# Putting minus the maximum into the score banks: a VectorE copy in place of a one-row matmul

## The edit

In cross-attention, from the third pair on, the matmul with the ones is gone. One transfer takes the 512 values of minus the maximum into a row (four did before), a second spreads that row to 16 partitions, and a third from these to the other 112. VectorE copies the spread tile into each of the three score banks, in steps 9, 10 and 11 of the pair before, putting the queries in order as it does. The low parts of tiles 9 and 11 of every pair are made by GpSimd instead of VectorE. VectorE adds a finished sequence to the residual in the second pair of the next one instead of in the third. The first two pairs keep the old way.

```diff
+        mb = [t.rearrange("p a q c -> p (a q c)").bitcast(F32) for t in (zn_hi, zn_lo)]
+        FAN = 8
+        POOL_LO = (9, 11)
+        def by_block(bank):
+            return bank[:].rearrange("p (j c) -> p j c", j=4)
+        def by_query(rows):
+            return rows.rearrange("p (c j) -> p j c", j=4)
...
+        PLAIN = 2
+        SEED_BY = ('dve', 'dve', 'dve')
+        SEED_STEP = {0: 9, 1: 10, 2: 11}
... SyncE
+                if st is CROSS and pr.g >= PLAIN:
+                    dst = ct_hi[AUG:AUG + 1, pr.bs % 2, m_row(pr)]
+                    sp.dma_start(dst.bitcast(F32), negm[:, q, :].bitcast(F32)).then_inc(s["mrow_in"][q], 16)
+                    return
+            def spread_row(pr):
+                sp.wait_ge(s["mrow_in"][pr.hp % st.nq], rows_in(st, pr))
+                dst, first = mb[pr.g % 2], P // FAN
+                src = ct_hi[AUG:AUG + 1, pr.bs % 2, m_row(pr)].bitcast(F32).rearrange("p (o c) -> p o c", o=1).to_broadcast([1, first, W])
+                sp.dma_start(dst[0:first], src).then_inc(mb_first[pr.g % 2], 16)
+            def spread_rest(pr):
+                dst, first = mb[pr.g % 2], P // FAN
+                sp.wait_ge(mb_first[pr.g % 2], 16 * (pr.g // 2))
+                src = dst[0:first].rearrange("p (o c) -> p o c", o=1).to_broadcast([first, FAN - 1, W])
+                sp.dma_start(dst[first:P], src).then_inc(mb_in[pr.g % 2], 16)
...
                     if new:
                         load_end(sp, pr.b + 1, (pr.bs + 1) % 2)
+                    if spread:
+                        spread_row(after)
+                    if new:
                         d_rows(pr.b + 1, 0)
                         d_rows(pr.b + 1, 1)
+                    if spread:
+                        spread_rest(after)
                     if after:
                         kap_rows(after, 0)
... GpSimd
+            def low_part(pr, t):
+                s, k = S["cross"], CROSS.slot(pr.hp, t)
+                pool.wait_ge(s["exp_done"], pr.g * CT + t + 1)
+                g.tensor_tensor(out=p_lo[:, k, :], in0=p_32[:, k, :], in1=p_hi[:, k, :].bitcast(F32),
+                                op=ALU.subtract).then_inc(plo_pool, 1)
...
                         for n in range(4):
                             low_difference(pool, pr.b + 1, n)
+                    if st is CROSS:
+                        for t in POOL_LO:
+                            low_part(pr, t)
... VectorE
+            def seed_scores(pr, t):
+                dve.wait_ge(mb_in[pr.g % 2], 16 * (pr.g // 2))
+                dve.wait_ge(S["cross"]["exp_done"], pr.g * CT + t - NSB + 1)
+                v.tensor_copy(by_block(s_ps[CROSS.bank(pr.g, t)]), by_query(mb[pr.g % 2])).then_inc(seeded[t], 1)
...
+                    if st is CROSS and t in POOL_LO:
+                        return
...
+                        after = pr.next(1, last)
+                        if st is CROSS and after and after.g >= PLAIN:
+                            for n in range(NSB):
+                                if t == SEED_STEP[n] and SEED_BY[n] == "dve":
+                                    seed_scores(after, n)
                         if ahead:
                             low_part(*ahead)
...
-                        if t == 0 and pr.hp == 2 and not (isinstance(pr.b, int) and pr.b == 0):
+                        if t == 0 and pr.hp == (2 if st is SELF else 1) and not (isinstance(pr.b, int) and pr.b == 0):
                             add_batch(st, pr.b - 1)
... TensorE
-                    if t < NSB:
-
+                    if t < NSB and pr.g < PLAIN:
                         mm(dst[:], ones0[:], ct_hi[:, kp, m_row(pr)], start=True, stop=False)
+                    if t < NSB and pr.g >= PLAIN:
+                        pe.wait_ge(seeded[t], pr.g - PLAIN + 1)
...
-                    pe.wait_ge(s["plo_done"], pr.g * st.nt + t + 1)
+                    if st is CROSS and t in POOL_LO:
+                        pe.wait_ge(plo_pool, pr.g * len(POOL_LO) + POOL_LO.index(t) + 1)
+                    else:
+                        pe.wait_ge(s["plo_done"], low_count(pr, t) if st is CROSS else pr.g * st.nt + t + 1)
```

## The computation

```python
def _attention(x, cond, wq, wk, wv, wo, bo):
    q = (x @ wq).reshape(B, Sq, N_HEADS, D_HEAD)
    k = (cond @ wk).reshape(B, Sk, N_HEADS, D_HEAD)
    v = (cond @ wv).reshape(B, Sk, N_HEADS, D_HEAD)
    attn = jnp.einsum('bqhd,bkhd->bhqk', q, k) * scale
    attn = jax.nn.softmax(attn, axis=-1)
    out = jnp.einsum('bhqk,bkhd->bqhd', attn, v).reshape(B, Sq, N_HEADS * D_HEAD)
    return out @ wo + bo
h = _layernorm(x, g1, b1)
x = _attention(h, h, wq1, wk1, wv1, wo1, bo1) + x
h = _layernorm(x, g2, b2)
x = _attention(h, cond, wq2, wk2, wv2, wo2, bo2) + x
h = _layernorm(x, g3, b3)
a, gate = jnp.split(h @ w_ff1 + b_ff1, 2, axis=-1)
ff = a * jax.nn.gelu(gate, approximate=False) @ w_ff2 + b_ff2
return ff + x
```

## The kernel as it stood

| | before |
|---|---|
| median of 3 runs | 1791.46 us |
| the profiled execution: time, span | 1791.98 us, 1789.8 us |
| TensorE busy | 1768.4 us (99%) |
| VectorE busy | 1453.7 us (81%) |
| ScalarE busy | 1448.2 us (81%) |
| GpSimd busy | 441.0 us (25%) |
| TensorE's share of the chain that ended last | 92% |
| granted TensorE clock | 1.00 |

### Its profile

How to read it: one execution, slowest core, us unless ns; L and a number is a source line. 1 busy time by engine, 2 the same in 40 slices (tenths; PEclk the granted TensorE clock), 3 DMA queues, 4 the chain that set the end, 5 groups by cost and what they waited for, 6 DMA issues and landing times.

```text
span 1789.8 us, 32265 instructions
## 1 busy us (share of the span) xinstructions
PE 1768.4 (99%) x10746; PEld 1532.0 (86%) x10746; DVE 1453.7 (81%) x2907; ACT 1448.2 (81%) x3164; POOL 441.0 (25%) x487
## 2 busy tenths in 40 slices
PE   8999999999999999999999999999999999999999
PEld 7888888878888888888888888888888888888877
DVE  6777777778888888888888888888888888888864
ACT  4778888868888887888888888888888888888883
POOL 1343333312230241024102421241223022301001
PEclk9999999999999999999999999999999999999999
DMA  5000010221123213212421141114111411131110
GB/s 131 1 2 2 9 34 2 39 52 40 39 70 86 45 40 86 66 41 47 100 52 40 39 112 40 39 42 120 40 40 43 116 40 40 40 98 39 40 39 24
DMA packets 137250, 90.16 MB, mean 50 GB/s; under 512 B 100160, under 2 KB 113344, under 8 KB 137088
## 3 DMA queue, kind: packets, MB, share of 16 engines
q1 hardware_dynamic: 136672, 87.98, 22.1%
q10 hardware_dynamic: 416, 0.13, 0.0%
HBM read 11.08 MB, written 1.05 MB: 7 GB/s over the span
## 4 chain that ended last, share of the span: by engine, by line
PE 92%; DMA 2%; SPq 2%; DVE 1%; ACT 1%; issue 1%; POOL 0%; ACTq 0%; DVEq 0%; POOLq 0%
PE bank L1614 21%; PE bank L1640 11%; PE bank L1643 11%; PE bank L1641 11%; PE bank L1578 10%; PE bank L1534 6%; PE bank L1609 3%; PE bank L1367 3%; PE bank L1574 2%; PE bank L1555 2%; PE bank L1557 2%; PE bank L1556 2%; PE bank L1595 2%; DMA x_new<-wt 2%; PE bank L1596 1%; PE bank L1597 1%
## 5 line engine op out<-in xcount | busy, mean ns | idle before, releaser
L1172 DVE TENSOR_TENSOR p_lo<-p,p_hi 128x512 fp32r<-128x512 f32 (+1 forms) x960 | 688.6, 718 | 11.1 <-ACT p_hi L881 10.3
L1153 DVE TENSOR_REDUCE mxp<-bank 128x1 f32<-128x400 f32 (+1 forms) x1024 | 560.6, 569 | 143.1 <-PE bank L1578 132.1
L880 ACT ACTIVATE p<-bank 128x512 f32<-128x512 f32 x960 | 587.9, 612 | 16.9 <-PE bank L1614 14.3
L881 ACT ACTIVATE p_hi<-bank 128x512 fp32r<-128x512 f32 x960 | 596.3, 621 | 0.0
L1578 PE MATMUL bank<-ct_hi,q_hi 96*128 96x400 f32 (+1 forms) x1024 | 320.0, 353 | 2.7 <-DVE mxp L1153 2.6
L745 POOL TENSOR_TENSOR o_sum<-o_sb,o_sum 128x256 f32<-128x256 f32 x112 | 89.3, 798 | 942.2 <-ACT o_sb L847 942.2
L1640 PE MATMUL bank<-p_hi,cn_hi 128*97 128x512 f32 x768 | 312.1, 406 | 0.4 <-ACT u_sb L796 0.4
L1643 PE MATMUL bank<-p_lo,cn_hi 128*97 128x512 f32 x768 | 302.8, 394 | 0.2 <-DVE p_lo L1172 0.2
L1641 PE MATMUL bank<-p_hi,cn_lo 128*97 128x512 f32 x768 | 301.7, 393 | 0.0
L1614 PE MATMUL bank<-q_lo,a_both 128*128 128x256 f32 x832 | 234.0, 281 | 0.0
L1614 PE MATMUL bank<-q_hi,x_new 128*128 128x256 f32 x832 | 233.8, 281 | 0.0
(11 more groups left out here) (153 smaller groups left out, 2830.2 us busy)
## 6 DMA issues: line engine op xcount, KB each, us to landing
x_new<-wt SPq DMA_DIRECT2D x128, 112.0 KB, 2.2
a_both<-wt SPq DMA_DIRECT2D x128, 112.0 KB, 2.2
x_new<-wt SPq DMA_DIRECT2D x128, 96.0 KB, 2.1
a_both<-wt SPq DMA_DIRECT2D x128, 96.0 KB, 2.1
x_new<-raw SPq DMA_DIRECT2D x16, 384.0 KB, 5.2
a_both<-raw SPq DMA_DIRECT2D x16, 384.0 KB, 4.5
craw<-in_ctx SPq DMA_DIRECT2D x8, 576.0 KB
q_hi<-negm SPq DMA_DIRECT2D x256, 0.5 KB, 2.0
```

The source lines that it names most:

```text
L880: nc.scalar.activation(p_32[0:kr, k, :], s_ps[bank][0:kr, :], ACT.Exp, scale=SCALE)
L881: nc.scalar.activation(p_hi[0:kr, k, :], s_ps[bank][0:kr, :], ACT.Exp, scale=SCALE).then_inc(s["exp_done"], 1)
L1153: v.tensor_reduce(mxp[:, k, n // 4, n % 4:n % 4 + 1], mx[n % len(mx)][:, 0:MXW[n % 4]], AX.X, ALU.max).then_inc(s["mx_read"], 1)
L1172: v.tensor_tensor(out=p_lo[0:kr, k, :], in0=p_32[0:kr, k, :], in1=p_hi[0:kr, k, :].bitcast(F32), op=ALU.subtract).then_inc(s["plo_done"], 1)
```

## Timing with the edit

Change in run time: +4.6%.

The changed kernel takes 1874.04 us (median of 4 runs, 1871.67 to 1876.56) against 1791.64 us before: 1.0463 times as long, 95% interval 1.0445 to 1.0482. It is 82 us slower.

A forecast was written before the change was run, and what follows sets the result against it. TensorE was taken to bound the kernel: 1791 us, less 43 for removed matmuls, plus 9 for VectorE's surplus and 15 for GpSimd's lateness, gave 1772; some 5 us of overlap made it 1767 us, range 1752 to 1783.

The forecast's parts named there:

- TensorE bounds the kernel, and the matmuls taken out are worth 0.23 us each, 43 us in all: Cross pairs: TensorE busy 175.4 of 176.7 us; three matmuls fewer in each of 62 pairs save 0.69 us a pair.
- the sum without any wait: Whole kernel: with the matmuls removed and nothing else waiting, the time would be 1748 us.
- The transfers that spread the row are not waited for: Cross pairs: three transfers start near the pair's beginning, wanted some 15 us later in step 9; no wait expected.
- A copy takes 0.65 us: VectorE's three 128x512 copies a pair: 0.65 us each, estimated from its 0.68 us subtraction.
- VectorE's surplus in steps 9 to 12: VectorE about 7 us of work, TensorE about 6; mostly absorbed, 0.1 to 0.2 us a pair, some 9 us allowed.
- GpSimd comes late in the sixth and seventh pair of a sequence: 15 us: Low part of tile 9 late: TensorE waits about 1.5 us in sixth pair, 0.7 in seventh; 15 us over seven sequences.
- VectorE is slowed beside GpSimd: VectorE's subtraction took 1.06 us instead of 0.68 beside a running GpSimd; one reason for the some 9 us allowed.
- The strongest way to the other side: VectorE, nearly full in steps 8 to 12, delays TensorE 0.8 us every pair; 1812 us with GpSimd stalls; slower 0.05.

## Looking back

### Why the prediction was wrong

The prediction was 1767 us, faster by 1.3%; the kernel takes 1874 us, slower by 4.6%. The main cause is that VectorE's copy of minus the maximum into a score bank reads every fourth value and so takes 1.07 us, three times a pair, in the steps where TensorE has no slack over VectorE. With copies that read in order (0.68 us each) the kernel takes 1814 us, 60 us less; with copies of 0.26 us (an eighth of the columns, the rest of the bank keeping what it held, and VectorE making all low parts) it takes 1751 us. The second cause is GpSimd: with its two subtractions a pair, and the addition to the residual a pair earlier, as the only parts of the change, the kernel takes 1823 us, 33 us more than before.

Step by step:

- *TensorE bounds the kernel, and the matmuls taken out are worth 0.23 us each, 43 us in all.* Right. With short copies the pair went from 21.46 to 20.77 us, 0.69 us less, and the kernel to 1751 us where the sum without any wait gave 1748. (The pair was put at 22.1 us: the 176.7 us taken for eight pairs hold 8.2 of them. The shares of the engines don't change by it.)
- *The transfers that spread the row are not waited for.* Right for the change: VectorE's copies waited for none of them, and with short copies TensorE's waits for transfers of score weights came to 3.6 us in all (6.4 before). When the row came over in four transfers instead of one, these waits were 17 to 18 us, with single ones of 2 to 3 us in the last pair of a sequence.
- *A copy takes 0.65 us, judged by a subtraction of the same shape (0.68 us).* This term was mis-sized, and it decided the outcome. The figure holds for a copy that reads in order (0.684 us measured). The one in the change reads fp32 values 16 bytes apart and takes 1.07 us. The Trainium skill, "SBUF — State Buffer", section "Specifications (TRN2)", says that SBUF is read in lines of 16 bytes and that full bandwidth needs at least two hits on each line; a read of every fourth fp32 value never hits a line twice in a row, and the two durations agree with it.
- *VectorE's surplus in steps 9 to 12 (of the 13 tiles of a pair) is mostly absorbed, 0.1 to 0.2 us a pair.* Right for the copy that was assumed, wrong for the one in the kernel. With copies of 0.68 us, the second to fourth pair of a sequence took 4.57 us from tile 9 to 12, 0.03 us more than with copies of 0.26 us; with the strided ones they took 5.73 us. With the strided copies and no subtraction on GpSimd the kernel took 1859 us, 109 us more than with short copies: 1.8 us for each of 62 pairs, against 2.4 us that the three copies were longer (3 times 1.07 less 0.26). Nor is there slack for the two subtractions as well: with in-order copies and all low parts on VectorE the kernel took 1807 us, 56 us more than with short copies, some 14 us of it in the last pair of seven sequences, where the four transfers of that kernel hold TensorE up by 2 us. VectorE's share of some 90%, an average over the whole pair, hides that it is full from tile 9 to 12 (100% with the strided copies and all low parts on VectorE) and half idle from tile 0 to 1 (52%).
- *GpSimd comes late in the sixth and seventh pair of a sequence: 15 us.* Right as a mechanism for the sixth, where TensorE waited 0.84 us for the low part of tile 9, less than the 1.5 us predicted. In the fifth, which had no term in the sum, and in the seventh, which had 0.7 us, another one was larger: with GpSimd's two subtractions alone the step from tile 9 to 10 grew by 1.3 and 1.4 us there.
- *VectorE is slowed beside GpSimd, by some 0.4 us for an instruction.* Mis-sized, and misread. VectorE's subtraction isn't slowed, it is held until GpSimd's instruction has ended. The trace before shows it already: all 80 of VectorE's subtractions over 0.8 us long ended 0.55 us after one GpSimd instruction, so the excess depends on how long that one still runs. Beside GpSimd's two subtractions in a row it was held for both: in the fifth pair it took 3.34 us beside two and 2.10 us beside one, and ended 0.55 us after the last in both. With one subtraction on GpSimd instead of two the kernel took 1805 instead of 1823 us. The Trainium skill, "SBUF — State Buffer", section "SBUF: two separate sides", calls the port pair that the two engines share an exclusive lock, held for the whole of an instruction by whichever starts first, also between a VectorE instruction with two SBUF inputs and a GpSimd one that reads SBUF. The ends 0.55 us behind GpSimd's agree with the lock; the order of the starts does not show who gets it here, as VectorE's record began 0.25 us before the first of GpSimd's two subtractions and it was served behind the second.
- *The strongest way to the other side: VectorE holds TensorE up in every pair.* This is what happened, by more: the pair takes 22.69 us against the 20.77 that it would without the matmuls, 1.9 us where 0.8 was named, and 0.2 more for GpSimd's stalls. It had no chance of its own beyond the 0.05 given to "slower".

The parts don't add up, since they delay the same three steps: GpSimd's subtractions cost 33 us alone, 15 us on top of the strided copies and 7 us on top of the in-order ones (the last is hardly clear of the spread of the runs, 1812 to 1818 and 1805 to 1814 us).

### What to carry to other kernels

Before work is moved from the busiest engine to another, cost it on the other engine with the access pattern that it will have there, and add it up over the steps in which it lands, not over the stage: VectorE at some 90% on average was full where it mattered. A permutation inside a copy is not free. Work that GpSimd takes over from VectorE is best placed where VectorE has no instruction with two SBUF operands to do just then: in this kernel two subtractions in a row on GpSimd cost VectorE the length of both.

### What was not expected of the hardware

- VectorE's fp32 copy of 128x512 from SBUF to a PSUM bank: 0.684 us in order, 1.07 us reading every fourth value.
- VectorE's subtraction of two SBUF operands did not get its turn between two GpSimd subtractions in a row, though it stood ready before the first (in the kernel that keeps the matmuls with the ones): its record begins at 1009.06 us, while GpSimd is at an addition; GpSimd's two begin at 1009.31, and VectorE's ends at 1012.40, 0.55 us after them. Fourteen of VectorE's fifteen subtractions over 1.4 us long in that trace ended about 0.55 us after two such GpSimd instructions. Beside GpSimd's other work it was held for one instruction only, also where the next followed directly (62 of the 80 cases in the trace before, 0.81 to 1.36 us long). Why it isn't served between the two subtractions stays open.
- TensorE's granted clock fell behind some of its stalls: behind three microseconds with 1.48 us of work the granted clock was 0.50 for some 3.4 us, and a matmul of 512 columns took 0.43 us instead of 0.23. The change has eight such stretches in cross-attention and the kernel with the low parts back on VectorE has none, so that a part of the 15 us that GpSimd's subtractions cost on top of the strided copies can be the clock, at most some 14 us (an estimate from 27 us at half speed); how much was not separated. The kernel with GpSimd's two subtractions and the matmuls with the ones kept had stalls of the same kind (steps of 3.1 to 3.4 us) and no such stretch in cross-attention: its 33 us are not the clock.
